# Transposing and repacking the quantized FFN weights in half-size jobs with two staging buffers

## What was changed

Each repacking job is cut into two jobs of half the rows, and the one staging buffer becomes two of half the size, used in turn. This holds for w1 and w2 (32 jobs become 64) and for w3 (44 become 88). A wait is added before the hidden activations are written over the place of the w3 buffers, for the end of w3's repacking; w3 jobs still left by then are emitted first. The cadence of 8 jobs per 15 attention tiles stays.

```diff
-    rpb = RC.take("rpb", [128, H], BF16)
+    H2 = H // 2
+    rpb = [RC.take(f"rpb_{i}", [128, H2], BF16) for i in range(2)]
...
-    rpb3 = RB.take("rpb3", [128, D], BF16)
+    HF3 = 2 if D >= 1024 else 1
+    D2 = D // HF3
+    rpb3 = [RB.take(f"rpb3_{i}", [128, D2], BF16) for i in range(2)]
...
-              for c0 in range(0, H, H // 4)] + [("r", ht, 0) for ht in range(HT)]
+              for c0 in range(0, H, H // 4)] + [
+        ("r", ht, hf) for ht in range(HT) for hf in range(HF3)]
...
-                tl = P.dma("sy", rpb3[:, 0:D], w3q.ap()[:, ht * 128:(ht + 1) * 128],
-                           waits=[t_rp3_free, t_w3q_done], transpose=True)
+                hf = cc0
+                b3 = w3r_i % 2
+                w3r_i += 1
+                tl = P.dma("sy", rpb3[b3][:, 0:D2],
+                           w3q.ap()[hf * D2:(hf + 1) * D2,
+                                    ht * 128:(ht + 1) * 128],
+                           waits=[t_rp3_free[b3], t_w3q_done], transpose=True)
...
         for dt in range(DT):
-            repack_jobs.append((qsrc, qdst, mi, dt))
+            for hf in range(2):
+                repack_jobs.append((qsrc, qdst, mi, dt, hf))
...
-            tl = P.dma("sy", rpb[:, 0:H], qsrc.ap()[:, dt * 128:(dt + 1) * 128],
-                       waits=[t_rpb_free, t_qdone[mi]], transpose=True)
+            qsrc, qdst, mi, dt, hf = repack_jobs[rp_i]
+            b = rp_i % 2
+            tl = P.dma("sy", rpb[b][:, 0:H2],
+                       qsrc.ap()[hf * H2:(hf + 1) * H2,
+                                 dt * 128:(dt + 1) * 128],
+                       waits=[t_rpb_free[b], t_qdone[mi]], transpose=True)
...
             tw = P.dma("sw", dst, src, waits=[tl])
-            t_rpb_free = tw
+            t_rpb_free[b] = tw
...
         for hc in range(NHC):
+            if lb == 0 and (hc * 2 + 2) * 2048 > w3ch_rel:
+                while w3_i < len(w3jobs):
+                    emit_tail(8)
...
-                            waits=[t_sg, t_x2, t_hid_free])
+                            waits=[t_sg, t_x2, t_hid_free,
+                                   (t_w3T_all[0]
+                                    if (ht + 1) * 2048 > w3ch_rel
+                                    else None)])
```

More of the change, by code:

```diff
@@ L626, in build_nc @@
     W3W = H // 4
+    w3ch_rel = RB.cur
     w3ch = RB.take("w3ch", [128, W3W], F32)
@@ L636, in build_nc @@
     w3jobs = [("q", r0, c0) for r0 in range(0, D, 128)
-              for c0 in range(0, H, H // 4)] + [("r", ht, 0) for ht in range(HT)]
+              for c0 in range(0, H, H // 4)] + [
+        ("r", ht, hf) for ht in range(HT) for hf in range(HF3)]
     w3_i = 0
+    w3r_i = 0
     t_w3ch_free = None
@@ L642, in build_nc @@
     t_w3c_free = None
-    t_rp3_free = None
+    t_rp3_free = [None, None]
     t_w3T_all = [None]
     def emit_w3_some(k):
-        nonlocal w3_i, t_w3ch_free, t_w3q_done, t_w3a_free, t_w3c_free
-        nonlocal t_rp3_free
+        nonlocal w3_i, w3r_i, t_w3ch_free, t_w3q_done, t_w3a_free, t_w3c_free
         for _ in range(k):
@@ L676, in emit_w3_some @@
                 ht = idx
-                tl = P.dma("sy", rpb3[:, 0:D], w3q.ap()[:, ht * 128:(ht + 1) * 128],
-                           waits=[t_rp3_free, t_w3q_done], transpose=True)
-                dst = bass.AP(w3qT, ht * 128 * 512,
-                              [[512, 128], [H * 512, D // 512], [1, 512]])
-                src = bass.AP(rpb3, 0, [[D, 128], [512, D // 512], [1, 512]])
+                hf = cc0
[5 more added lines that the diff above has]
+                           waits=[t_rp3_free[b3], t_w3q_done], transpose=True)
+                dst = bass.AP(w3qT, ht * 128 * 512 + hf * (D2 // 512) * (H * 512),
+                              [[512, 128], [H * 512, D2 // 512], [1, 512]])
+                src = bass.AP(rpb3[b3], 0, [[D2, 128], [512, D2 // 512], [1, 512]])
                 tw = P.dma("sw", dst, src, waits=[tl])
-                t_rp3_free = tw
+                t_rp3_free[b3] = tw
             w3_i += 1
@@ L690, in build_nc @@
         for dt in range(DT):
-            repack_jobs.append((qsrc, qdst, mi, dt))
+            for hf in range(2):
+                repack_jobs.append((qsrc, qdst, mi, dt, hf))
     rp_i = 0
-    t_rpb_free = None
+    t_rpb_free = [None, None]
     t_rp_done = [None, None]
     def emit_repack_some(k):
-        nonlocal rp_i, t_rpb_free
+        nonlocal rp_i
         for _ in range(k):
@@ L700, in emit_repack_some @@
                 return
-            qsrc, qdst, mi, dt = repack_jobs[rp_i]
-            tl = P.dma("sy", rpb[:, 0:H], qsrc.ap()[:, dt * 128:(dt + 1) * 128],
-                       waits=[t_rpb_free, t_qdone[mi]], transpose=True)
-            dst = bass.AP(qdst, dt * 128 * 256,
-                          [[256, 128], [D * 256, H // 256], [1, 256]])
-            src = bass.AP(rpb, 0, [[H, 128], [256, H // 256], [1, 256]])
+            qsrc, qdst, mi, dt, hf = repack_jobs[rp_i]
[4 more added lines that the diff above has]
+                       waits=[t_rpb_free[b], t_qdone[mi]], transpose=True)
+            dst = bass.AP(qdst, dt * 128 * 256 + hf * (H2 // 256) * (D * 256),
+                          [[256, 128], [D * 256, H2 // 256], [1, 256]])
+            src = bass.AP(rpb[b], 0, [[H2, 128], [256, H2 // 256], [1, 256]])
             tw = P.dma("sw", dst, src, waits=[tl])
-            t_rpb_free = tw
+            t_rpb_free[b] = tw
             if rp_i + 1 >= len(repack_jobs) or repack_jobs[rp_i + 1][2] != mi:
```

## The program it belongs to

```python
def _bitlinear(x, w):                     # w quantized to -1, 0, 1
    gamma = jnp.mean(jnp.abs(w))
    q = jnp.clip(jnp.round(w / (gamma + 1e-08)), -1.0, 1.0)
    return jnp.matmul(x, q.T)

xn = _layernorm(x)
q, k, v = rope(xn @ wq.T + bq), rope(xn @ wk.T + bk), xn @ wv.T + bv
s = causal_softmax_attention(q, k, v) @ wo.T + bo      # scores / sqrt(64)
hidden = jax.nn.sigmoid(_bitlinear(xn, w1)) * _bitlinear(xn, w2)
g = jax.nn.silu(_bitlinear(hidden, w3))
out = x + s * g
```

## Where the time went without the edit

| what | value |
|---|---|
| time, median of 2 runs | 8402.73 us (8379.29 to 8426.18) |
| the profiled execution's own time | 8245.5 us |
| its span, slowest of 8 cores | 8243.7 us (8191.2 to 8243.7) |
| PE busy | 4273.6 us (52%) |
| DVE busy | 2564.6 us (31%) |
| ACT busy | 1369.7 us (17%) |
| chain that ended last, by engine | PE 41%, DMA 26%, DVE 19%, issue 6% |
| w1 and w2 repacking loads | 32, median 7.5 and 7.3 us from issue to landing |
| w1 and w2 repacking stores | 32 of 1408 KB, median 8.8 and 8.4 us |
| w3 repacking load and store | 44 each, median 4.6 and 3.4 us |

### Its profile

The page is one execution under the profiler, slowest core; times in us unless marked ns, Lnnn a source line. Parts: engine busy times, 40 slices in busy tenths (PEclk is TensorE's granted clock), DMA queues, the critical chain, the costliest instruction groups (busy, mean ns, idle before and its releaser), DMA issues.

```text
span 8243.7 us, 51340 instructions; the slowest of 8 cores (8191.2 to 8243.7 us)
## 1 busy us (share of the span) xinstructions
PE 4273.6 (52%) x15760; PEld 1492.4 (18%) x15760; DVE 2564.6 (31%) x3595; ACT 1369.7 (17%) x1656; POOL 839.7 (10%) x1364
## 2 busy tenths in 40 slices
PE   0011115645444434350132227666889996799977
PEld 0000002212111000000000001111234443344433
DVE  0154445545223444430133334444212211122111
ACT  0000001222011333320122223333001100011000
POOL 0000003434010010100000000000000001100011
PEclk9855557777776555555555555555899998899988
DMA  9855563344333232377522225500232223322232
GB/s 109 137 165 169 173 169 108 81 110 89 79 87 79 77 93 76 95 170 175 133 72 80 80 75 125 120 5 0 54 95 82 72 76 107 93 82 72 86 107 78
DMA packets 734797, 811.37 MB, mean 98 GB/s; under 512 B 504256, under 2 KB 574272, under 8 KB 731456
## 3 DMA queue, kind: packets, MB, share of 16 engines
q0 software_dynamic: 92160, 360.79, 17.1%
q1 hardware_dynamic: 593984, 300.48, 15.3%
q10 hardware_dynamic: 48384, 146.82, 6.2%
HBM read 533.23 MB, written 222.30 MB: 92 GB/s over the span
## 4 chain that ended last, share of the span: by engine, by line
PE 41%; DMA 26%; DVE 19%; issue 6%; SPq 3%; ACT 3%; another core or an unknown queue 1%; POOL 1%; DVEq 0%; ACTq 0%; POOLq 0%
PE p L1073 8%; PE p L1007 7%; PE p L1019 7%; DMA gch<-w 7%; PE psc L832 6%; PE psS L792 5%; DVE rcs L838 5%; DMA w3ch<-w 4%; SPq L97 3%; DMA w1q<-q2c 3%; PE pqkv L486 3%; PE ps L908 3%; DVE q2c L434 2%; DMA w2q<-q2c 2%; DVE gacc L263 2%
## 5 line engine op out<-in xcount | busy, mean ns | idle before, releaser
L832 PE MATMUL psc<-expb,VBUF 128*65 128x512 bf16 x1280 | 675.5, 630 | 1169.0 <-DVE expb L810 842.1
L800 ACT ACTIVATE expb<-psS,negm 128x1024 bf16<-128x1024 f32 x640 | 708.5, 1113 | 1181.0 <-PE psS L792 1180.9
L486 PE MATMUL pqkv<-wXT,XNT 128*128 128x512 bf16 x3072 | 756.3, 403 | 107.0 <-ACT qe L498 90.6
L1073 PE MATMUL p<-w3b,HIDT 128*128 128x512 bf16 x2816 | 627.0, 387 | 210.3 <-DMA w3b<-w3qT 210.3
L1007 PE MATMUL p<-XNT,w12b 128*128 128x512 bf16 x2816 | 640.5, 381 | 61.0 <-issue 37.4
L792 PE MATMUL psS<-qtb,ktb 64*128 64x512 bf16 x1280 | 659.3, 617 | 18.6 <-DMA ktb<-k_sc 18.6
L1019 PE MATMUL p<-XNT,w12b 128*128 128x512 bf16 x2816 | 636.4, 379 | 1.6 <-DMA w12b<-w2qT 1.5
L321 PE MATMUL pstr<-id_sb,xcb 128*128 128x128 bf16 x256 | 29.8, 310 | 1020.1 <-DVE xcb L308 1020.1
L838 DVE RECIPROCAL rcs<-psc 1x512 bf16<-1x512 f32 x128 | 429.4, 3355 | 269.5 <-PE psc L832 268.6
L263 DVE TENSOR_REDUCE gacc<-gch 128x1 f32<-128x1024 f32 (+1 forms) x272 | 321.8, 1187 | 459.4 <-DMA gch<-w 459.0
L1032 DVE TENSOR_SCALAR x2b<-p 128x256 bf16<-128x256 f32 x352 | 149.5, 425 | 971.0 <-PE p L1019 951.9
(11 more groups left out here) (107 smaller groups left out, 3034.2 us busy)
## 6 DMA issues: line engine op xcount, KB each, us to landing
gch<-w ACTq DMA_DIRECT2D x256, 512.0 KB, 4.5
dch<-w POOLq DMA_DIRECT2D x176, 512.0 KB, 4.7
w3ch<-w POOLq DMA_DIRECT2D x64, 704.0 KB, 5.5
w3b<-w3qT SPq DMA_DIRECT2D x16, 2816.0 KB, 16.9
w1q<-q2c POOLq DMA_DIRECT2D x88, 256.0 KB, 2.4
w2q<-q2c POOLq DMA_DIRECT2D x88, 256.0 KB, 2.4
w1qT<-rpb POOLq DMA_DIRECT2D x16, 1408.0 KB, 8.8
w2qT<-rpb POOLq DMA_DIRECT2D x16, 1408.0 KB, 8.4
```

Of the source, the lines that this page charges most:

```text
L486: P.emit("pe", (lambda pp, dtt, ltt, wbb: lambda e: e.matmul(pp[:, :], XNT[:, dtt * L + ltt * 128:dtt * L + ltt * 128 + 128], wXT[wbb][:, ...
L800: t_exp = P.emit("act", (lambda ps_, ex_, gl, nn: lambda e: e.activation(ex_[:, 0:gl * 512], ps_[:, 0:gl * 512], AF.Exp, bias=negm[:, nn:n ...
L832: t_cm = P.emit("pe", (lambda vs, ex_, jj, st, sp: lambda e: e.matmul(psc[:, :], vs, ex_[:, jj * 512:(jj + 1) * 512], start=st, stop=sp))( ...
L1073: lambda e: e.matmul(pp[:, l4 * 512:(l4 + 1) * 512], HIDT[:, ht_ * 1024 + ltl_ * 128: ht_ * 1024 + ltl_ * 128 + 128], w3b[hh][:, hl * 512: ...
```

## Measured

Run time went down by 4.2%.

| what | before | after |
|---|---|---|
| time, median | 8406.77 us (8306.29 to 8620.13, 10 runs) | 8148.16 us (7981.08 to 8197.89, 11 runs) |
| ratio to before | | 0.9582, 95% interval 0.9446 to 0.9718 |
| the profiled execution's own time | 8245.5 us | 8020.4 us |
| ratio when timed again beside before, later | | 0.9742, interval 0.9607 to 0.9877 |

The change made the kernel faster. The two timings differ by 1.6 points, with overlapping intervals.

What follows compares the result with a forecast made beforehand. Attention was taken to be held up by the repacking of w1 and w2, a 361 us stall; 130 us from overlap and 176 us from moved tiles, 306 us in sum, gave 8095 us, 3.7% faster, range 8010 to 8200.

Steps and rivals of the forecast that it cites:

- The stall and its length: In attention beside the w1 and w2 repacking: PE, DVE and ACT idle from near 3660 to 4021 us, a 361 us stall.
- The moved tiles: Beside the w1 and w2 repacking: 64 jobs put 120 attention tiles there instead of 60, taking 176 us off attention's end.
- The overlap of load and store: In the w1 and w2 repacking: load and store overlap, 529 us become an estimated 400, ending about 130 us earlier.
- The sum: Over the stall behind the repacking: moved tiles and overlap together win 306 us of 361 us.
- The other side: In the repacking: half-size transfers keep most fixed cost without overlap, 640 us; time 8340 us, within 2% (chance 0.11).
- What was said not to matter: w3's repacking, 88 jobs all emitted before tile 580 of 640, and the new wait before the hidden activations should not show.

## Afterwards

### Why the prediction was right

The main cause of the gain is that 120 attention tiles instead of 60 stand beside the repacking of w1 and w2, since a job of half the size still counts as one of 8 jobs per 15 tiles. Before, attention had nothing left to do about 180 us into a repacking of 529 us and waited 365 us for w3's first load, which stands behind the repacking stores in GpSimd's queue. It stopped after 225 tiles; after the change it stops after 285. With the pace changed alone (full-size jobs, one buffer, each counted as two) the kernel took 8061.8 against 8225.9 us, ratio 0.9796, and the wait was 168 us although the repacking still took 521 us. The rest of the gain is the shorter repacking.

- **The stall and its length.** The forecast read a stall of 361 us behind the repacking and not, for instance, behind attention's own loads. In the trace after, attention runs on until about 3830 us, and the stall left is 105 to 143 us over the cores. This step was right.
- **The moved tiles, forecast at 176 us.** 60 tiles at 2.94 us of undisturbed pace. The pace alone brought 164 us (ratio 0.9796, interval 0.9768 to 0.9824, of 8225.9 us). Right to 12 us.
- **The overlap of load and store, forecast at 130 us.** This term was mis-sized. The prediction took the DMA engines' busy share, 0.72 of 529 us, as the work to be done, 381 us, and set the repacking at 400 us, which is engines 0.95 busy. It took 450 to 492 us, and 425 to 465 us in a second profile. With two half buffers but the old pace the kernel was 0.7% faster (interval 0.3% to 1.1%), about 58 us; w3's first load landed 92 us earlier there. The step that failed is that two buffers would fill the engines. The work did stay near 381 us: on core 3 share times length was 0.71 x 529 = 376 us before, 0.57 x 672 = 383 with one half buffer, and with two 0.80 x 492 = 394 in the first profile and 0.90 x 451 = 406 in the second. But the share reached only 0.80 and 0.90 there, since each buffer's store had to end before its next load and load and store slowed each other: with one half buffer a load takes 4.8 us and a store 4.8 to 5.0 us; with two buffers, side by side, 6.0 to 7.9 and 5.6 to 7.1 us. Nor would more filling have helped: four buffers raised the share to 1.12, and the rate stayed. It was 172 to 174 GB/s with full-size jobs in turn, 191 to 221 with two half buffers and 205 to 212 with four (cores 0, 3 and 6). The Trainium skill, page "DMA: Bandwidth & Descriptors", section "Issuing engines are not separate DMA queues", says that transfers started by different engines run on the same 16 DMA engines and interleave there. The stretching of a load from 4.8 us to as much as 7.9 us beside a store agrees with it.
- **The sum.** Forecast 306 us; 164 + 58 = 222 us in the two parts, 225 us between the profiled executions. That the forecast time, 8095 us, lies near the first median of 8148.16 us is in part luck: the sum was taken off a median of 8402.73 us, 157 us above the profiled execution, while 306 us was more than the change gave. In relative terms the forecast was 0.963, the first ratio 0.958 and the second 0.974.
- **The other side.** The case against was that halves keep their fixed cost, don't overlap, and stretch the repacking to 640 us. Forced through one half buffer the repacking did take 672 us, 10.5 us a job, and the kernel took 8202.5 and 8206.6 us, still a little below the 8225.9 us before, since the tiles beside it pay for that. In the change itself the halves do overlap.
- **What was said not to matter.** w3's repacking in halves and the added wait: with w3's repacking put back to full-size jobs in one buffer the kernel took 7991.6 to 8001.3 us, beside 7994.7 us for the faster of two runs of the change. The added wait was not taken out by itself, but in the first profile after, w3's last repacking store was issued at 5246 us at the latest, and the output projection, which comes before the FFN, starts at 5534 us at the earliest. Right.

The two terms, the moved tiles and the earlier end of the repacking, add up in the profiles. All are medians over the 8 cores, in us. The landing is read from the start of ScalarE's first work on w3, the end of attention from its last exponential, and both are compared with the kernel before.

| kernel | moved tiles | w3's first load lands earlier by | sum | attention ends earlier by |
|---|---|---|---|---|
| new pace alone, one full-size buffer | 176 | -12 | 164 | 169 |
| two half buffers alone, old pace | 0 | 92 | 92 | 87 |
| one half buffer, new pace | 176 | -137 | 39 | 38 |
| the change | 176 | 62 | 238 | 237 |
| the change, second profile | 176 | 104 | 280 | 284 |

What stays open is why w3's first load landed 42 us earlier in the second profile of the same kernel than in the first, and what holds the rate near 200 to 220 GB/s when two or four transfers are in flight: the transposing loads, the stores or the memory that the cores share. No run here separates them.

### What to carry to other kernels

Where side jobs are mixed into the main work at a fixed count per step, the size of a job sets how much main work stands beside them; before buying more buffers, compare the length of the side stage with the main work emitted inside it, and change the count first: here that alone brought about 70% of the gain. A second buffer is worth what the transfers gain when they run together, and the busy share of one alone does not tell that. A stall behind an in-order queue is best read from the first instruction after it: which queue issued its input, and what stood ahead there.

### What the runs showed of the hardware

- The DMA busy share followed the work only up to two buffers. Share times length of the repacking on core 3 was 376 us with one full-size buffer, 383 with one half-size buffer, 394 and 406 with two and 1.12 x 449 = 503 with four. From two to four the share rose from 0.90 to 1.12 while the rate went from 208 to 203 GB/s. A mean of 1.12 is no share of time any more.
- The instruction that issues a transposing load took longer, the more buffers the loads had. With one, two and four half buffers its median on SyncE's queue was 2.7, 3.9 and 5.9 us (core 3, w1; 2.7 to 3.0, 3.5 to 3.9 and 4.9 to 6.4 over all cores and both weights; min/median/max in ns, first and last start us; the second fence is the kernel after, run again):

```profile
L97 SPq DMA_TRANSPOSE rpb<-w1q x32: 2487/2746/6724, 3177.2 to 3782.1; - x32
```

```profile
L97 SPq DMA_TRANSPOSE rpb<-w1q x32: 2932/3948/7925, 3176.9 to 3672.5; - x32
```

```profile
L97 SPq DMA_TRANSPOSE rpb<-w1q x32: 3073/5908/15663, 3189.1 to 3683.7; - x32
```

A load that stands behind such jobs in the same queue, as attention's q and k do, is issued only after them: PE waited 106 us for one k load with one half buffer, where the jobs ahead of it each waited for the one buffer.
